# Attention scores and row maxima on 64 rows of TensorE, heads split between the two halves of the array

## What was changed

A head's 64 rows are used alone. Heads 0 and 2 of a group of four lie in partitions 0 to 63 of `QS` and of the keys (`KS`, which has no zeros and replaces `KZ`), heads 1 and 3 in partitions 64 to 127, and each matmul names its half. The causal mask of a diagonal tile, once one matmul of 128 rows, is now two of 64 rows. A PSUM bank takes the scores of at most two heads, both of the same half. The scheduler keeps one time for each half of the array, so that a matmul of one half may be placed 0.02 us after one of the other. The order of the heads in the weights and in the additive rows follows.

```diff
+def half(j):
+    return j % 2
+def place(g, j):
+    return 2 * g + j // 2
...
 def score_steps(l, u, g, kt):
     n = next(p[2] for p in pieces(l, u) if p[0] == kt)
-    many = heads_at_once(n)
-    many = many if 4 % many == 0 else 1
-    return [("score", l, u, g, kt, j, many) for j in range(0, 4, many)]
+    many = min(2, heads_at_once(n))
+    return [("score", l, u, g, kt, j, many) for j in range(4 // many)]
...
+PE_ISSUE = 0.02
...
-    for e in range(2):
-        step(("zero", e), ("v", 4.3, []))
...
+def halves(name):
+    if name[0] == "max":
+        return half(name[4])
+    return half(name[5]) if name[0] == "score" else None
...
+            if e == "t":
+                top = max(can, key=way.get)
+                if halves(top[1]) is None or half_free[halves(top[1])] > now + 1e-9:
+                    can = [op for op in can if all(half_free[h] <= now + 1e-9 for h in ((0, 1) if halves(op[1]) is None
+                                                                                      else (halves(op[1]),)))]
+                    if halves(top[1]) is None and top not in can or not can:
+                        continue
...
+            if e == "t":
+                for h in ((0, 1) if halves(op[1]) is None else (halves(op[1]),)):
+                    half_free[h] = free_at[e]
+                running.append((free_at[e], None))
+                free_at[e] = free_at[e] if halves(op[1]) is None else now + PE_ISSUE
...
-        negmask = sb("negmask", [P, P], BF16)
+        rowsel = sb("rowsel", [P, 2, P], BF16)
+        negrows = sb("negrows", [P, 2, P], BF16)
...
-        KZ = sb("KZ", [P, 2, H // 2, S], BF16)
+        KS = sb("KS", [P, H // 2, S], BF16)
...
+        def rows_of(j):
+            return slice(HROWS * half(j), HROWS * (half(j) + 1))
...
-                        last = pe.matmul(to[:, 0:hi - lo], QS[:, h // 2, a * P:(a + 1) * P], KZ[:, h % 2, h // 2, lo:hi],
-                                         start=True, stop=not tail)
-                        if tail:
-                            last = pe.matmul(to[:, at - lo:at - lo + P], identb[:, :], negmask[:, :], start=False, stop=True)
+                        last = pe.matmul(to[:, 0:hi - lo], QS[rows_of(j), place(g, j), a * P:(a + 1) * P],
+                                         KS[rows_of(j), place(g, j), lo:hi], start=True, stop=not tail)
+                        for k in range(2 * tail):
+                            last = pe.matmul(to[:, at - lo:at - lo + P], rowsel[rows_of(j), k, :], negrows[rows_of(j), k, :],
+                                             start=False, stop=(k == 1))
...
                         for k in range(many):
-                            h = 4 * g + j + k
-                            last = pe.matmul(to[:, k * n * P:(k + 1) * n * P], KZ[:, h % 2, h // 2, kt * P:(kt + 1) * P],
-                                             QS[:, h // 2, lo * P:(lo + n) * P], start=True, stop=True)
+                            last = pe.matmul(to[:, k * n * P:(k + 1) * n * P],
+                                             KS[rows_of(j), place(g, j + 2 * k), kt * P:(kt + 1) * P],
+                                             QS[rows_of(j), place(g, j + 2 * k), lo * P:(lo + n) * P], start=True, stop=True)
...
-                        act.activation(exps(l, u, g, kt)[:, j:j + many, :],
+                        act.activation(exps(l, u, g, kt)[:, j:j + 2 * many - 1:2, :],
                                        ring_bank(s, many * n).rearrange("p (j n) -> p j n", j=many), ACT.Exp).then_inc(sm["s_exp"], 1)
...
-                    elif s[0] == "zero":
-
-                        e = s[1]
-                        dve.memset(KZ[HROWS * (1 - e):HROWS * (2 - e), e, :, :].bitcast(I32), 0).then_inc(sm["v_zero"], 1)
...
                             for w in (1, 0):
                                 lo, n = made(l, c, w)
-                                to = KZ[:, e, :, lo * P:(lo + n) * P] if w else QS[:, :, lo * P:(lo + n) * P]
-                                sp.dma_start(to[at:at + EXTRA],
+                                to = (QS, KS)[w]
+                                sp.dma_start(to[at:at + EXTRA, :, lo * P:(lo + n) * P],
                                              SCR[l, c, w].rearrange("s (e d m) t -> e s d m t", e=2, d=HD)[e]).then_inc(done, 16)
```

More of the change, by code:

```diff
@@ L57 @@
 MASK_ROW = ALIBI_ROW + 6
+def half(j):
+    return j % 2
+def place(g, j):
+    return 2 * g + j // 2
+ROWS_HEADS = np.array([2 * m + e for e in range(2) for m in range(H // 2)])
+ROWS = [(h, d) for e in range(2) for d in range(HD) for h in ROWS_HEADS[e * H // 2:(e + 1) * H // 2]]
+ROW_FEATURE = np.array([h * HD + d for h, d in ROWS])
+ROW_HEAD = np.array([h for h, _ in ROWS])
 def f32_parts(v):
@@ L101, in additive_rows @@
                 query[2, MASK_ROW + i, :, i * P:(i + 1) * P] = 1.0
[L102 to L108, removed]
+    return key, query[:, :, ROWS_HEADS, :]
 def columns(parts):
@@ L276 @@
            'p_norm': 7.9,
-           'zero': -21.2,
            'p_spread': -4.9,
@@ L338, in all_steps @@
             ps = {("d", ("stack", l, c)) for c in chunks_over(l, (position(l, a), 1)) + chunks_over(l, (lo // P, n // P))}
-            ps = sorted(ps) + [("v", ("zero", e)) for e in range(2)] + [("d", ("load", f"{k}{e}")) for e in range(2) for k in ("keys", "rows")]
+            ps = sorted(ps) + [("d", ("load", f"{k}{e}")) for e in range(2) for k in ("keys", "rows")]
             if part == 1:
@@ L523, in plan @@
     free_at = dict.fromkeys("tsvgd", 0.0)
+    half_free = [0.0, 0.0]
     banks, bank, before, last = list(range(RING)), {}, {}, {}
@@ L572 @@
            ("v", "m_logits"): "v_logits", ("v", "m_x"): "v_x", ("v", "w_late"): "v_late", ("v", "w_early"): "v_early", ("v", "ones"): "v_ones",
-           ("v", "zero"): "v_zero", ("g", "draw"): "g_draw",
+           ("g", "draw"): "g_draw",
            ("g", "diag"): "g_diag", ("g", "split"): "g_split", ("g", "p_stats"): "g_stats", ("g", "p_square"): "g_square",
@@ L733, in _ @@
                         _, l, u, g, j, a, lo, hi = s
-                        h = 4 * g + j
                         if not stacks_seen:
-                            pe.wait_ge(sm["v_zero"], 2)
+                            pe.wait_ge(sm["g_draw"], 1)
                             for e in range(2):
@@ L1288, in _ @@
                         pool.memset(HALF[:, :], -0.5)
-                        link(pool.memset(negmask[:, :], 0.0))
+                        pool.memset(rowsel[:, :, :], 0.0)
+                        link(pool.memset(negrows[:, :, :], 0.0))
                         for mat in (ident, identb):
@@ L1292, in _ @@
                                                pattern=[[-1, P]], channel_multiplier=1)
-                        pool.affine_select(out=negmask[:, :], in_=negmask[:, :], compare_op=ALU.is_ge, fill=MASKED, base=0,
-                                           pattern=[[-1, P]], channel_multiplier=1).then_inc(sm["g_draw"], 1)
+                        for e in range(2):
+                            part = slice(HROWS * e, HROWS * (e + 1))
+                            if e:
+                                link(last)
+                            for k in range(2):
+                                pool.affine_select(out=rowsel[part, k, :], in_=rowsel[part, k, :], compare_op=ALU.not_equal,
+                                                   fill=1.0, base=HROWS * k, pattern=[[-1, P]], channel_multiplier=1)
+                                last = pool.affine_select(out=negrows[part, k, :], in_=negrows[part, k, :],
+                                                          compare_op=ALU.is_ge, fill=MASKED, base=HROWS * k,
+                                                          pattern=[[-1, P]], channel_multiplier=1)
+                        last.then_inc(sm["g_draw"], 1)
                     elif s[0] == "diag":
@@ L1384, in _ @@
                             "w_late": lambda n: (W[:, WAT["gate"]:], weights[:, WAT["gate"]:]),
-                            **{f"keys{e}": lambda n: (KZ[extra[int(n[-1])], int(n[-1]), :, :], keys) for e in range(2)},
+                            **{f"keys{e}": lambda n: (KS[extra[int(n[-1])], :, :], keys) for e in range(2)},
                             **{f"rows{e}": lambda n: (QS[extra[int(n[-1])], :, :],
-                                                      query_rows[0].rearrange("r (m e) t -> e r m t", e=2)[int(n[-1])])
+                                                      query_rows[0].rearrange("r (e m) t -> e r m t", e=2)[int(n[-1])])
                                for e in range(2)},
@@ L1414, in _ @@
                                 sp.dma_start(QS[at + EXTRA:at + HROWS, :, :],
-                                             query_rows[l].rearrange("r (m e) t -> e r m t", e=2)[e]).then_inc(done, 16)
+                                             query_rows[l].rearrange("r (e m) t -> e r m t", e=2)[e]).then_inc(done, 16)
                             for w in (1, 0):
```

(4 more changed lines are left out.)

## The computation

```python
x = x + 0.5 * ffn(layernorm(x))     # layer 0
x = x + attn(layernorm(x))          # layer 1
x = x + 0.5 * ffn(layernorm(x))     # layer 2

# in ffn (layers 0 and 2)
scores = einsum('bhqd,bhkd->bhqk', q, k) * HD ** (-0.5)
scores = where(causal, scores, -inf)
attn   = softmax(scores, axis=-1)
ao     = einsum('bhqk,bhkd->bhqd', attn, v)
# in attn (layer 1)
attn = einsum('bhqd,bhkd->bhqk', q, k) * scale
attn = attn + slopes[h] * rel[q, k]
attn = softmax(attn, axis=-1)
out  = einsum('bhqk,bhkd->bhqd', attn, v)
```

## The kernel as it stood

| | |
|---|---|
| median of three runs | 674.26 us (670.77 to 675.64) |
| span of the profiled execution (its own time isn't listed apart from the three above) | 670.3 us, core 7 |
| cores | 660.0 to 670.3 us |
| busy: PE, PEld, DVE, ACT, POOL | 567.2, 305.6, 461.9, 390.1, 141.1 us |
| mean granted TensorE clock, core 7 | 0.941 |
| DMA | 23.84 MB, mean 36 GB/s |

### Profiler output for the unedited kernel

The page is one execution under the profiler, slowest core; times in us unless marked ns, Lnnn a source line. Parts: engine busy times, 40 slices in busy tenths (PEclk is TensorE's granted clock), DMA queues, the critical chain, the costliest instruction groups (busy, mean ns, idle before and its releaser), DMA issues.

```text
span 670.3 us, 14468 instructions; the slowest of 8 cores (660.0 to 670.3 us)
## 1 busy us (share of the span) xinstructions
PE 567.2 (85%) x4616; PEld 305.6 (46%) x4616; DVE 461.9 (69%) x1124; ACT 390.1 (58%) x719; POOL 141.1 (21%) x375
## 2 busy tenths in 40 slices
PE   2769759999999991889699999999996399899765
PEld 1644325555565650444233334445452155466544
DVE  6329739979879522899588989899751397585343
ACT  1316436586696880367467777667796067458621
POOL 6225312211214301112000100012141134221010
PEclk9999969999999996899899999999998589899969
DMA  8341410000001114030300000000023402000000
GB/s 140 140 115 47 135 37 2 4 2 1 3 2 50 49 24 101 3 96 7 90 2 2 3 2 2 4 3 2 3 64 64 102 18 61 16 5 2 9 1 8
DMA packets 36560, 23.84 MB, mean 36 GB/s; under 512 B 5400, under 2 KB 35336, under 8 KB 36360
## 3 DMA queue, kind: packets, MB, share of 16 engines
q1 hardware_dynamic: 36488, 22.92, 14.2%
HBM read 13.58 MB, written 8.91 MB: 34 GB/s over the span
## 4 chain that ended last, share of the span: by engine, by line
PE 70%; DMA 12%; DVE 6%; SPq 5%; issue 4%; ACT 2%; POOL 1%; POOLq 0%; DVEq 0%; ACTq 0%
PE PS L792 18%; PE PS L772 18%; PE PS L749 16%; PE PS L895 8%; DMA QS<-scratch_parts 7%; DVE NM L1042 3%; PE PS L727 2%; DMA W<-weights 2%; PE PS L904 2%; SPq L1419 2%; PE PS L752 1%; DMA QS<-CTS 1%; PE PS L761 1%; PE PS L835 1%; DMA scratch_parts<-PARTS 1%
## 5 line engine op out<-in xcount | busy, mean ns | idle before, releaser
L1042 DVE TENSOR_REDUCE NM<-PS 128x1 f32<-128x512 f32 (+1 forms) x544 | 313.5, 633 | 82.3 <-PE PS L752 44.0
L922 ACT ACTIVATE EXPS<-PS 128x512 f32<-128x512 f32 x496 | 270.7, 602 | 117.6 <-PE PS L772 114.9
L749 PE MATMUL PS<-KZ,QS 128*128 128x512 bf16 (+1 forms) x544 | 182.7, 378 | 43.4 <-DMA QS<-scratch_parts 27.6
L772 PE MATMUL PS<-QS,KZ 128*128 128x256 bf16 (+2 forms) x992 | 193.8, 278 | 15.9 <-DMA QS<-CTS 12.8
L792 PE MATMUL PS<-EXPS,V 128*32 128x256 f32 (+2 forms) x1984 | 156.3, 392 | 0.8 <-ACT EXPS L922 0.7
L772 PEld LDWEIGHTS PS<-QS,KZ 128*128 128x128 bf16 x992 | 76.9, 99 | 128.2 <-issue 89.9
L749 PEld LDWEIGHTS PS<-KZ,QS 128*128 128x128 bf16 x544 | 54.3, 101 | 94.6 <-issue 34.6
L895 PE MATMUL PS<-HID,W 128*128 128x256 f32 x228 | 61.7, 415 | 5.2 <-ACT HID L1007 5.0
L792 PEld LDWEIGHTS PS<-EXPS,V 128*32 128x32 f32 x1984 | 40.7, 109 | 54.4 <-issue 31.2
L1317 POOL CAST CT<-NM 128x8 bf16<-128x8 f32 (+2 forms) x44 | 8.5, 193 | 245.6 <-DVE NM L1053 124.8
L1303 POOL TENSOR_SCALAR_AFFINE_SELECT EXPS<-EXPS 128x512 f32<-128x512 f32 x48 | 30.3, 635 | 109.0 <-ACT EXPS L922 90.8
(11 more groups left out here) (116 smaller groups left out, 465.2 us busy)
## 6 DMA issues: line engine op xcount, KB each, us to landing
KZ<-scratch_parts SPq DMA_DIRECT2D x16, 192.0 KB
scratch_parts<-PARTS SPq DMA_DIRECT2D x15, 192.0 KB, 2.2
QS<-scratch_parts SPq DMA_DIRECT2D x14, 192.0 KB
scratch_parts<-PARTS SPq DMA_DIRECT2D x18, 128.0 KB, 2.3
W<-weights SPq DMA_DIRECT2D x1, 2050.0 KB, 15.4
QS<-query_rows SPq DMA_DIRECT2D x6, 256.0 KB, 10.7
KZ<-scratch_parts SPq DMA_DIRECT2D x4, 384.0 KB
scratch_parts<-PARTS SPq DMA_DIRECT2D x3, 384.0 KB, 2.7
```

The lines of the kernel that those rows point to most:

```text
L749: last = pe.matmul(to[:, 0:hi - lo], QS[:, h // 2, a * P:(a + 1) * P], KZ[:, h % 2, h // 2, lo:hi], start=True, stop=not tail)
L772: last = pe.matmul(to[:, k * n * P:(k + 1) * n * P], KZ[:, h % 2, h // 2, kt * P:(kt + 1) * P], QS[:, h // 2, lo * P:(lo + n) * P], start= ...
L922: act.activation(exps(l, u, g, kt)[:, j:j + many, :], ring_bank(s, many * n).rearrange("p (j n) -> p j n", j=many), ACT.Exp).then_inc(sm[" ...
L1042: dve.tensor_reduce(NM[:, i % 2, (lo - k0 * P) // BANK, a - a0, j:j + 1], ring_bank(s, hi - lo), AXX, ALU.max, negate=True).then_inc(sm["v ...
```

## Expected

TensorE was taken to bound the attention stretches, with VectorE the near next limit. From 674 us, 25 came off for full attention stretches and 2 for the start, giving 647 us, range 626 to 675.

## Timing with the edit

The kernel now needs 11.1% more time.

The kernel became slower: 755.66 us (median of 744.07, 753.28, 758.05 and 779.95) against 673.61 us, and the ratio is 1.1105 (95% interval 1.1053 to 1.1157). That is 75 us of loss. The forecast was 647 us. The profiled execution took 744.07 us, its span is 742.3 us.

What follows compares the result with a forecast made beforehand.

Steps and rivals of the forecast that it cites:

- Row halves overlap: Attention stretches, TensorE: neighbouring score and maximum matmuls in different array halves overlap, hiding perhaps 60 us of some 210 us.
- VectorE would rise to 95% busy and give 25 us: Full attention stretches, roughly 350 us: VectorE, 86 to 90% busy, rises to about 95%, shortening them by 7%, 25 us.
- doubled mask matmuls: Causal masking on TensorE: its 192 matmuls double, about 0.06 us each, adding 12 us serial or 6 us paired.
- two-head banks: Where only one tile of queries is scored: about 64 more exponentials, on an engine with room.
- a mild rival at 672 us: TensorE: gaps bring a lower granted clock, which gives the gain back, near 672 us; no separate chance given.

## Looking back

### Why the prediction was wrong

**The main cause.** The kernel lost 75 us, from 673.6 to 748.7 (755.7 as the median of all four runs), and the largest part, 40 us or more, because the scheduler planned a new order on overlapping halves, and that order is worse on the chip than the one planned serially. With 64 rows kept and the scheduler's halves taken out, the kernel took 708.9 us, 40 us less; with 128 rows the same step was from 733.8 to 682.1 us, 52 us. In the middle layer at 128 rows it cost 28 us on the profiled core (242.5 to 270.3), with the clock at 0.98 and 0.97, VectorE busy for 197 us in both and ScalarE for 168 and 172. The forecast said nothing of the order, and this omission was its largest miss. It weighed the new rule of the scheduler in no term of the sum, though the diff shows it. The scheduler's table of extra priorities stayed as it was but for one entry; whether other priorities would suit the new rule, no run tests.

**Row halves overlap: right.** The forecast had neighbours of different halves run side by side and hide perhaps 60 us of TensorE time. A score and a maximum started within 0.01 us of each other, where before each took 0.21 to 0.22 us. Of 1554 neighbouring pairs of 64-row matmuls 412 start together (303 of 1580 when the order is planned without halves), and at the steps of a lone matmul they hide an estimated 50 us. So the size was near; what failed is that the kernel would get shorter by it. The page "TensorE: Matmul & The Clock Gate" of the Trainium skill, Part 3 on packing small matmuls, gives about 4 ns between such starts; most of this trace's are 3 to 7 ns, so it nearly agrees.

**VectorE would rise to 95% busy and give 25 us: wrong.** This is the term that made the forecast. From 100 to 150 us and from 400 to 450 us, two full stretches of attention, VectorE was busy 42.8 and 44.4 us of 50, before 42.9 and 45.1. The freed TensorE time did not reach it, and ScalarE waited 164 us for scores, before 115 us. Why the order planned on overlap is worse is only in part known. In it a maximum of the middle layer held its PSUM bank 2.29 us on the chip, 1.96 before, and 82 of 231 scores started just when their bank came free, before 13 of 232. When a maximum was placed only while a second bank was free, the middle layer went from 265 to 256 us on the median core, and layers 0 and 2 stayed as they were. That fits banks as a part of the cause, but does not show it: how many scores waited hardly changed (74), and with 64 rows and the serial plan a maximum held its bank 2.16 us and 68 scores waited for theirs, yet that layer took 248 us. Forbidding less urgent steps to overtake did not help (752.8 us, with nearly the same bank times, and 264 us in that layer). What makes up the 23 us between the 265 of the change and the 242 of 128 rows planned serially stays open.

**Masks and banks.** The forecast priced the doubled mask matmuls at 6 to 12 us and the two-head banks at nothing. The banks, with the other small parts of the change, cost 7 us: with 128 rows and a serial plan the kernel took 682.1 us against 675.1. The last layer, which has the additional exponentials, grew from 99 to 107 us. The masks were not measured alone.

**A changed array shape costs time at each change: not foreseen.** With the same order, 64 rows took 27 us more than 128 (708.9 against 682.1), and 15 us more in the order of the change (748.7 against 733.8). Ahead of a matmul on the whole array a score of 256 columns takes 0.200 us from start to start if it has 64 rows, and 0.109 if it has 128. The 212 changes that the 64 rows add make some 19 us of TensorE time by this, an estimate.

**A lower clock: seen as a mild rival at 672 us, far too mild.** The 64-row kernels stood at 1.2 GHz for 180 us (serial plan) and 177 us (the change) on the median core, the same two orders with 128 rows for 94 and 109 us. In the last layer of the order planned on halves, 128 rows gave 8 us at that level and a layer of 112 us, 64 rows 52 us and 128 us, with the same work on VectorE and ScalarE. In the middle layer of that order 64 rows also had 31 us more at that level (46 against 15), and the layer was no longer for it (265 against 268 us). The forecast looked for gaps as the trigger. In the changed kernel the clock also fell where TensorE's records left no gap: it was busy 3.81 of the 4.00 us before 643.7 us, and from there to 671.0 us the profile has the lower level (a row has the stretch and its length, the busy us of TensorE, its weight loads, VectorE, ScalarE and GpSimd, then the granted clock):

```profile
639.70:643.70 4.00, 3.81 (x43) 2.12 (x41) 3.50 (x10) 2.13 (x6) 0.97 (x3) 1.00 0.03 6
643.70:671.00 27.30, 27.26 (x143) 11.75 (x141) 9.46 (x41) 12.68 (x28) 1.21 (x4) 0.50 0.00 1
```

That is an engine without gaps at 1.2 GHz for 27 us. The kernel before was at the full clock from 577.3 us to the last exponential of that layer at 629.4 us, for instance:

```profile
600.00:610.00 10.00, 10.00 (x111) 6.95 (x111) 9.63 (x35) 6.55 (x10) 0.43 (x1) 1.00 0.02 4
```

How the 27 us for the rows divide into changes of shape, masks and clock, less what pairing gave, no run here tells apart. By the estimates the changes (19 us) and the 192 added masks (11 us at 0.056 each) about equal the 32 us that pairing hides in that order, which leaves the clock as the likeliest; that is argued, not shown.

### What to carry to other kernels

When a change also feeds a scheduler or a tuned order, run the two apart before you believe either: here the order cost two to three times what the rows did, and the scheduler's model showed only a part of it (562 to 575 us planned, 682 to 734 measured). Faster matmuls pay only if the next engine's work was waiting for them. Before using a part of the array, count how often the stream changes between shapes, and watch the granted clock.

### What the runs showed of the hardware

- Matmuls of different row halves start mostly 0.003 to 0.007 us apart. A change between 64-row matmuls and ones on the whole array adds about 0.09 us (0.109 to 0.200, and 0.109 to 0.205 us). A step from a score to the 32-column values matmuls costs as much whether the score has 128 rows or 64 (0.202 and 0.199 us).
- The busy share of TensorE in the profile does not tell its clock: 27.26 us of 27.30 busy, at a granted clock of 0.50. With a given order, 64 rows instead of 128 took the time at 1.2 GHz on the median core from 94 to 180 us and from 109 to 177 us. The page "TensorE: Matmul & The Clock Gate" of the Trainium skill, section "What's actually happening", says that the gate is set by how busy the engine has been; by these rows the busy share that the profile prints does not tell which level was granted.
